# One product for the keys, the softmax scale in the exponential, transposes in two halves and another order: two transformer decoder layers on eight cores

## The chip, the cores and the metric

One Trainium2 chip, all 8 cores. Each core works on 2 of the 16 sequences and shares nothing with the others. The metric is the device time of the slowest core in microseconds (us).

## What is computed

Two layers one after the other, on x of shape (16, 128, 128) with a context of the same shape. Each layer: self-attention, cross-attention to the context, and experts. 16 heads of 8 features; layer 0 has biases and layer norms, layer 1 has masks and RMS norms. Cut to what matters here:

```python
q = (q_in @ wq + bq).reshape(Bq, Sq, H, hd)
k = (k_in @ wk + bk).reshape(Bq, -1, H, hd)
v = (v_in @ wv + bv).reshape(Bq, -1, H, hd)
scores = jnp.einsum('bqhd,bkhd->bhqk', q, k) / np.sqrt(hd).astype(q.dtype)
attn = jax.nn.softmax(scores, axis=-1)
out = jnp.einsum('bhqk,bkhd->bqhd', attn, v).reshape(Bq, Sq, Dm)
return out @ wo + bo
# layer 1, before its softmax
scores = jnp.where(mask[:, None, :, :] == 0, NEG, scores)   # NEG = -65504.0
# experts of layer 0 (8 of them, top 2); layer 1 has silu, 8 experts and a shared one
y = jax.nn.relu(xf @ e_w1[e] + e_b1[e]) @ e_w2[e] + e_b2[e]
out = out + cw[:, e:e + 1] * y
```

## The kernel before

A core's two sequences are called items 0 and 1 (`b`). An item passes through four attention stages (`st` 0 to 3: self and cross of layer 0, self and cross of layer 1), with the experts of layer 0 after stage 1 and those of layer 1 after stage 3. In each of these every token is sent through every expert, and its gate (zero for most) weighs the result.

The order of all work is a table of words, ORDER (line 91). A word is a piece, an item, a stage or layer, and a running number: `s2.1.0.3` is the fourth group of second scores of item 1 in stage 0. Each engine walks through the whole table and does the pieces that it knows, in that order, so an engine that waits in one piece holds all its later ones. Semaphores connect the engines.

One attention stage, piece by piece. `kproj` (TensorE, line 375) makes the keys and the values; `qproj` (393) makes the queries. `kh` (ScalarE, 644) and `ab` (VectorE, 763) split the keys in a rounded high part and a rest; with the weights repeated for each half `a` of the features, the two products of `kproj` hold the same 64 features in both halves of the partitions, and the column LO leaves KHM nonzero in partitions 64 to 127 alone, so that AB comes to hold the high part in partitions 0 to 63 and the rest in 64 to 127. `ka` (VectorE, 777) and `kc` (GpSimd, 1060) multiply AB by masks of heads into A, `kb` (GpSimd, 1083) copies A's high half into KB. `qh`, `qf` (ScalarE, 660), `qa` (VectorE, 796) and `ql` (GpSimd, 1071) do the like for the queries, which are scaled by 1/sqrt(8) there. `s1` (line 406) are rounded scores, from which `mx` (VectorE) takes each row's maximum; `nm`, `nt`, `sc`, `sd` bring its negative back, transposed, as rows of QB. `s2` (453) are the scores in full with the maximum subtracted, `ex` (ScalarE, 683) their exponential into PT, `av` the values weighed by it, `ot0` (VectorE) and `ot1` (ScalarE) copy two halves of that into OT, `tk` (line 499) turns the four blocks of OT by transposition, `nr` divides by the sums, `hb` turns again, `at` copies, `op` is the output projection. `rs` adds the residual and takes moments, `pw` (GpSimd) is the power -1/2, `yn` the normalised tokens, `fm` (518) turns them, `ns` (ScalarE) copies them to XT. In layer 1 the masks come in as one more product in `s1` and `s2`, and `mz`, `cw` with the small tiles CA and CE account for keys whose score is NEG.

The experts: `h` (527) makes 512 hidden values in four products, `hr` the activation (in layer 1 a Tanh on ScalarE and, by `hs`, a product on VectorE), `y` (543) the second product in four, `ad` (VectorE) adds it with its gate.

`w0` to `w3` (lines 352 to 369) are filler products with zeros in WARM, three or so at a time, at places where TensorE would otherwise stand still.

## Time and profile before

| what | us |
|---|---|
| median of three runs | 155.4 (154.94 to 156.11) |
| the profiled execution's own time | 154.76 |
| its span on the slowest core | 152.9 (others from 151.6) |
| TensorE busy | 140.4, 92% of the span |
| VectorE busy | 103.6, 68% |
| ScalarE busy | 76.2, 50% |
| GpSimd busy | 48.7, 32% |

Busy time on TensorE contains the fillers (9.7 us in three groups of line 349). In the names of the profile PE is TensorE, DVE VectorE, ACT ScalarE, POOL GpSimd. A fp32 product of TensorE is recorded as two instructions. An idle time in brackets stands before an instruction, with what ended it; a start minus the start before it tells how long a pipelined instruction held its engine, since recorded durations of neighbours overlap.

### The profile page before, as it was taken

The page shows a single profiled execution, that of the slowest core. Times are in us where ns is not written, and L with a number is a line of the kernel's source. Part 1 is how long each engine was busy: PE and PEld are TensorE (multiplying, and loading weights), DVE is VectorE, ACT ScalarE, POOL GpSimd, SP SyncE. Part 2 cuts the span into 40 slices and gives each one's busy share as a digit, 9 for nine tenths or more (in the row PEclk, how much of TensorE's full clock was granted, in tenths as well). Part 3 has the DMA queues.
Part 4 walks back from the last instruction along what each step waited for, and adds up shares of the span by engine and source line. Part 5 has one row for each costly group of instructions (what it writes and reads, how often), then busy time and mean ns, then how long its engine had stood idle before and what let it go on. Part 6 is the DMA issues. An engine that isn't in the chain of part 4 may idle for free.

```text
span 152.9 us, 3414 instructions; the slowest of 8 cores (151.6 to 152.9 us)
## 1 busy us (share of the span) xinstructions
PE 140.4 (92%) x1218; PEld 116.6 (76%) x1218; DVE 103.6 (68%) x320; ACT 76.2 (50%) x209; POOL 48.7 (32%) x94
## 2 busy tenths in 40 slices
PE   7879899988999999999999849999699999999993
PEld 1546575574579999999986626797379899999993
DVE  0499785967944358555687698775797477647572
ACT  3554467275377566665537605665237433421420
POOL 4487617482730020112702385606330001000000
PEclk9999999999999999999999999999999999999999
DMA  4999999999940000000000000000000000000001
GB/s 124 156 297 284 244 354 234 314 345 319 330 175 2 0 0 4 0 0 0 0 6 0 0 2 4 0 0 4 0 0 0 4 2 0 4 0 0 0 4 34
DMA packets 7088, 12.42 MB, mean 81 GB/s; under 512 B 920, under 2 KB 2080, under 8 KB 7072
## 3 DMA queue, kind: packets, MB, share of 16 engines
q1 hardware_dynamic: 6784, 12.13, 27.3%
q8 instruction: 10, 0.16, 0.4%
q10 hardware_dynamic: 288, 0.08, 0.2%
q14 instruction: 6, 0.05, 0.1%
HBM read 12.07 MB, written 0.13 MB: 80 GB/s over the span
## 4 chain that ended last, share of the span: by engine, by line
PE 69%; DVE 15%; issue 7%; DMA 3%; POOL 2%; ACT 2%; ACTq 0%; POOLq 0%
PE SC L539 20%; PE TB L559 11%; PE OB L559 10%; DVE MX L805 5%; PE SC L481 4%; PE SC L483 3%; DMA CV<-consts 3%; PE SC L426 3%; PE OB L494 3%; PE TB L506 2%; PE SC L349 2%; PE SC L494 2%; DVE QA L799 2%; PE SC L478 1%; PE TB L450 1%
## 5 line engine op out<-in xcount | busy, mean ns | idle before, releaser
L1106 POOL TENSOR_TENSOR RD<-RE,EXPN 128x1 f32<-128x1 f32 x12 | 6.6, 552 | 55.8 <-DVE RE L876 28.6
L721 ACT ACTIVATE HT<-SC,CV 128x128 f32<-128x128 f32 x64 | 18.3, 369 | 11.6 <-PE SC L539 6.0
L685 ACT ACTIVATE PT<-SC 128x512 f32<-128x512 f32 x32 | 18.7, 597 | 9.6 <-PE SC L483 9.3
L481 PE MATMUL SC<-QA,A 128*128 128x256 f32 x64 | 20.8, 349 | 0.4 <-DVE QB L829 0.3
L726 ACT ACTIVATE HT<-SC 128x512 f32<-128x512 f32 x18 | 10.5, 597 | 17.5 <-PE SC L539 13.6
L990 DVE SCALAR_TENSOR_TENSOR HT<-HT,SC 128x512 f32<-128x512 f32 x18 | 12.2, 686 | 9.3 <-ACT HT L726 9.2
L539 PE MATMUL SC<-XT,W1b 128*128 128x128 f32 x144 | 18.3, 275 | 0.0
L805 DVE TENSOR_REDUCE MX<-SC 128x4 f32<-128x512 f32 x24 | 16.1, 687 | 2.3 <-PE SC L426 1.8
L539 PE MATMUL SC<-XT,W1a 128*128 128x128 f32 x128 | 17.3, 278 | 0.0
L539 PEld LDWEIGHTS SC<-XT,W1b 128*128 128x128 f32 x144 | 17.2, 192 | 0.0
L483 PE MATMUL SC<-QB,KB 128*128 128x256 f32 x64 | 16.5, 281 | 0.0
L539 PEld LDWEIGHTS SC<-XT,W1a 128*128 128x128 f32 x128 | 15.6, 192 | 0.6 <-issue 0.2
L1067 POOL TENSOR_SCALAR A<-AB,CV 128x256 fp32r<-128x256 f32 x24 | 11.7, 506 | 11.8 <-DVE AB L772 5.9
L481 PEld LDWEIGHTS SC<-QA,A 128*128 128x128 f32 x64 | 12.2, 191 | 2.3 <-issue 1.7
L426 PE MATMUL SC<-A,QA 128*128 128x512 f32 x24 | 11.9, 531 | 1.8 <-issue 1.2
L483 PEld LDWEIGHTS SC<-QB,KB 128*128 128x128 f32 x64 | 12.1, 189 | 0.4
L559 PE MATMUL TB<-W2b,HT 128*128 128x128 f32 x80 | 10.2, 275 | 0.0
L559 PEld LDWEIGHTS TB<-W2b,HT 128*128 128x128 f32 x80 | 9.6, 192 | 0.0
L799 DVE TENSOR_SCALAR QA<-QH,CV 128x256 fp32r<-128x256 f32 x16 | 7.8, 527 | 2.2 <-ACT QH L665 2.2
L1007 DVE SCALAR_TENSOR_TENSOR X<-OB,G,X 128x128 f32<-128x128 f32 x16 | 5.5, 348 | 5.5 <-PE OB L559 5.0
L1088 POOL TENSOR_SCALAR KB<-A 64x1024 fp32r<-64x1024 f32 x8 | 8.6, 1069 | 1.7 <-DVE A L784 1.3
L559 PE MATMUL OB<-W2a,HT 128*128 128x128 f32 x64 | 8.5, 276 | 0.0
(149 smaller groups left out, 284.6 us busy)
## 6 DMA issues: line engine op xcount, KB each, us to landing
W1b<-w SPq DMA_DIRECT2D x9, 256.0 KB, 7.2
W2b<-w SPq DMA_DIRECT2D x9, 256.0 KB, 9.6
W1a<-w SPq DMA_DIRECT2D x8, 256.0 KB, 7.2
W2a<-w SPq DMA_DIRECT2D x8, 256.0 KB, 8.1
WA<-att_w SPq DMA_DIRECT2D x3, 384.0 KB, 10.3
RV<-rows SPq DMA_DIRECT2D x1, 548.0 KB, 7.4
MI<-masks SPq DMA_DIRECT2D x1, 512.0 KB, 9.7
WA<-att_w SPq DMA_DIRECT2D x2, 192.0 KB, 3.5
```

The lines of the kernel that those rows point to most:

```text
L426: pe.matmul(o[:], QA[b][:, a, j, :], A[b][:, a], start=st < 2, stop=True, skip_group_check=True).then_inc(s1[b], 1)
L481: pe.matmul(half, A[b][:, a, 2 * c2 + cc, :], QA[b][:, a], start=st < 2, stop=False, skip_group_check=True)
L483: i = pe.matmul(half, KB[b][:, a, 2 * c2 + cc, :], QB[b][:, a], start=False, stop=True, skip_group_check=True)
L539: i = pe.matmul(SC[x % 2][b][:, c * S:(c + 1) * S], W1[l][:, e, c * 128:(c + 1) * 128], XT[(1, 4)[l]][b][:], start=True, stop=True)
L559: i = pe.matmul(y_bank(b, x), HT[x % 2][b][:, c, :], W2[l][:, e, c, :], start=c == 0, stop=c == HC - 1, skip_group_check=True)
L685: act.activation(PT[b][:, u, :], s2_bank(b, u)[:], ACT.Exp).then_inc(ex[b], 1)
L721: i = act.activation(HT[x % 2][b][:, c, :], SC[x % 2][b][:, c * S:(c + 1) * S], ACT.Relu, bias=B1[:, e, c:c + 1])
L726: act.activation(HT[x % 2][b][:].rearrange("p c t -> p (c t)"), SC[x % 2][b][:], ACT.Tanh, scale=0.5).then_inc(th[b], 1)
L799: i = dve.tensor_scalar(QA[b][:, :, j, :], QH[b][:], col(QM + j), None, ALU.mult)
L805: dve.tensor_reduce(MX[b][:, a, j, :], s1_bank(b, g)[:].rearrange("p (c k) -> p c k", c=CS), AX.X, ALU.max).then_inc(mx[b], 1)
L990: dve.scalar_tensor_tensor(HT[x % 2][b][:].rearrange("p c t -> p (c t)"), HT[x % 2][b][:].rearrange("p c t -> p (c t)"), 1.0, SC[x % 2][b] ...
L1067: i = pool.tensor_scalar(A[b][:, :, c, :], AB[b][:], col(CM + c), 1.0, ALU.mult, ALU.mult)
```

## The change

- The keys are one product of 128 columns instead of two: all 128 features lie across the partitions. Half `h` has its high part in its own partitions (`hi_rows`), written by ScalarE straight into AB, and its rest is written by VectorE into the other 64 partitions (`lo_rows`). KHM and its weights' repetition are gone; `kh` and `ab` are two instructions on 64 partitions each in every stage (in stages 2 and 3 they were one of 256 columns). A stage's weights are 5 instead of 6 blocks of 128 columns.
- `kb` is two copies of 64x512, and the second reads partitions 64 to 127 and writes 0 to 63. Each waits for the one before.
- The scale 1/sqrt(8) is taken from the queries and given to the exponential; the constants that are compared with scores are divided by it. The four small instructions that scaled biases into CB at the start go.
- CA is one instruction for both halves instead of two (stages 2 and 3).
- `tk` is two pieces, `tk0` (waits for `ot0`) and `tk1` (waits for `ot1`), of two transpositions each.
- ORDER is another order of the same pieces, with the same fillers.

```diff
-                for a in range(2):
-                    i = pe.matmul(SC[0][b][:, a * S:(a + 1) * S], WA[st][:, KW + a * D:KW + (a + 1) * D],
-                                  kv_of(b, st), start=True, stop=True)
-                i.then_inc(kp[b], 1)
+                pe.matmul(SC[0][b][:, 0:S], WA[st][:, KW:KW + D], kv_of(b, st), start=True,
+                          stop=True).then_inc(kp[b], 1)
...
-                    pe.wait_ge(kb[b], st + 1)
+                    pe.wait_ge(kb[b], 2 * st + 2)
...
-            def token_major(b, st):
-                pe.wait_ge(ot0[b], st + 1)
-                pe.wait_ge(ot1[b], st + 1)
...
-                for u in range(4):
+            def token_major(b, st, half):
+                if half == 0:
+                    pe.wait_ge(ot0[b], st + 1)
...
+                else:
+                    pe.wait_ge(ot1[b], st + 1)
+                for u in (2 * half, 2 * half + 1):
                     i = pe.transpose(TB[b][:, u * S:(u + 1) * S], OT[b][:, u, :], ID)
...
-            for a in range(2):
-                act.activation(CB[:, 4 * a:4 * a + 2], col(key_bias(a, 0), 2), ACT.Copy,
-                               scale=col(LO)).then_inc(c_act, 1)
-                act.activation(CB[:, 4 * a + 2:4 * a + 4], col(query_bias(a, 0), 2), ACT.Copy,
-                               scale=SCALE).then_inc(c_act, 1)
-            act.wait_ge(c_act, 5)
...
-                if st < 2:
-                    for h in range(2):
-                        i = act.activation(KHM[b][:, h, :], SC[0][b][:, h * S:(h + 1) * S],
-                                           ACT.Identity, scale=col(LO),
-                                           bias=CB[:, 4 * st + h:4 * st + h + 1])
-                else:
-                    i = act.activation(KHM[b][:].rearrange("p a t -> p (a t)"),
-                                       SC[0][b][:, 0:2 * S], ACT.Copy, scale=col(LO))
+                for h in range(2):
+                    r = hi_rows(h)
+                    if st < 2:
+                        i = act.activation(AB[b][r, h, :], SC[0][b][r, 0:S], ACT.Identity,
+                                           bias=CV[r, key_bias(st):key_bias(st) + 1])
+                    else:
+                        i = act.activation(AB[b][r, h, :], SC[0][b][r, 0:S], ACT.Copy)
...
-                act.activation(PT[b][:, u, :], s2_bank(b, u)[:], ACT.Exp).then_inc(ex[b], 1)
+                act.activation(PT[b][:, u, :], s2_bank(b, u)[:], ACT.Exp,
+                               scale=SCALE).then_inc(ex[b], 1)
...
-                if st < 2:
-                    for h in range(2):
-                        i = dve.scalar_tensor_tensor(AB[b][:, h, :], SC[0][b][:, h * S:(h + 1) * S],
-                                                     col(key_bias(st, h)), KHM[b][:, h, :],
-                                                     ALU.add, ALU.subtract)
-                else:
-                    i = dve.tensor_tensor(AB[b][:].rearrange("p a t -> p (a t)"),
-                                          SC[0][b][:, 0:2 * S],
-                                          KHM[b][:].rearrange("p a t -> p (a t)"), ALU.subtract)
+                for h in range(2):
+                    r, o = hi_rows(h), lo_rows(h)
+                    if st < 2:
+                        i = dve.scalar_tensor_tensor(AB[b][o, h, :], SC[0][b][r, 0:S],
+                                                     CV[r, key_bias(st):key_bias(st) + 1],
+                                                     AB[b][r, h, :], ALU.add, ALU.subtract)
+                    else:
+                        i = dve.tensor_tensor(AB[b][o, h, :], SC[0][b][r, 0:S], AB[b][r, h, :],
+                                              ALU.subtract)
...
-                pool.tensor_scalar(KB[b][0:HALF].rearrange("p a c t -> p (a c t)"),
-                                   A[b][0:HALF].rearrange("p a c t -> p (a c t)"), 1.0, 1.0,
-                                   ALU.mult, ALU.mult).then_inc(kb[b], 1)
+                for h in range(2):
+                    if h:
+                        pool.wait_ge(kb[b], 2 * st + 1)
+                    pool.tensor_scalar(KB[b][0:HALF, h].rearrange("p c t -> p (c t)"),
+                                       A[b][hi_rows(h), h].rearrange("p c t -> p (c t)"), 1.0, 1.0,
+                                       ALU.mult, ALU.mult).then_inc(kb[b], 1)
+                pool.wait_ge(kb[b], 2 * st + 2)
```

Of ORDER, two rows around the second block of item 1 (the rest reads likewise):

```diff
-ot1.0.0 s1.1.0.1 s1.1.0.2 ot0.0.0 mx.1.0.1 tk.0.0 nm.1.0.0 ql.1.0 nt.1.0.0 nr.0.0 mx.1.0.2 w2.1.0
-s1.1.0.3 sd.1.0.0 hb.0.0 sc.1.0.0 kproj.0.1 at.0.0 kh.0.1 mx.1.0.3 nm.1.0.1 op.0.0 s2.1.0.0
+ot0.0.0 s1.1.0.1 ot1.0.0 s1.1.0.2 mx.1.0.1 x0.0 tk0.0.0 nm.1.0.0 tk1.0.0 kproj.0.1 nr.0.0 ql.1.0
+nt.1.0.0 w2.1.0 s1.1.0.3 mx.1.0.2 hb.0.0 sc.1.0.0 sd.1.0.0 at.0.0 mx.1.0.3 w3.0.0 nm.1.0.1 op.0.0
```

On TensorE, from item 0's transpositions (`tk`, L506) of stage 0 to item 1's second shift rows (`nt.1.0.1`, the last L450), the kernel before does this. L387 and L390 are `kproj.0.1`, L511 `hb.0.0`, L515 `op.0.0`, L349 the fillers.

```order
39 L506 MATMUL TB<-CV,OT 128x128 x4
40 L450 MATMUL TB<-CV,NM 128x128
41 L349 MATMUL SC_1<-WARM 128x512 x2
42 L426 MATMUL SC_1<-A,QA 128x512
43 L511 MATMUL OB<-CV,AN 128x128
44 L387 MATMUL SC_0<-CF,WA 128x128 x2
45 L390 MATMUL SC_0<-WA,CF 128x128
46 L515 MATMUL OB<-WA,AT 128x128
47 L481 MATMUL SC_1<-QA,A 128x256
48 L483 MATMUL SC_1<-QB,KB 128x256
51 L349 MATMUL TB<-WARM 128x512 x3
52 L450 MATMUL TB<-CV,NM 128x128
```

And the changed one (L392 and L394 are now `kproj.0.1`, L355 the fillers, L454 the shift rows):

```order
39 L512 MATMUL TB<-CV,OT 128x128 x4
40 L392 MATMUL SC_0<-CF,WA 128x128
41 L394 MATMUL SC_0<-WA,CF 128x128
42 L454 MATMUL TB<-CV,NM 128x128
43 L355 MATMUL SC_1<-WARM 128x512 x2
44 L430 MATMUL SC_1<-A,QA 128x512
45 L517 MATMUL OB<-CV,AN 128x128
46 L355 MATMUL TB<-WARM 128x512 x3
47 L521 MATMUL OB<-WA,AT 128x128
48 L485 MATMUL SC_1<-QA,A 128x256
49 L487 MATMUL SC_1<-QB,KB 128x256
52 L454 MATMUL TB<-CV,NM 128x128
```

The key products went ahead of the first shift rows, and the three fillers from behind the first second-scores group to before the output projection.

On TensorE, item 1's first scores of stage 2 around `fm.0.3` (L520, the transposition of item 0's tokens), before. L425 is the product with the mask.

```order
228 L425 MATMUL OB<-MA,IDB 128x512
229 L426 MATMUL OB<-A,QA 128x512
230 L520 MATMUL OB<-CV,YN 128x128
231 L425 MATMUL SC_1<-MA,IDB 128x512
232 L426 MATMUL SC_1<-A,QA 128x512
233 L450 MATMUL TB<-CV,NM 128x128
```

And now, with L526 for `fm.0.3`:

```order
227 L429 MATMUL OB<-MA,IDB 128x512
228 L430 MATMUL OB<-A,QA 128x512
229 L429 MATMUL SC_1<-MA,IDB 128x512
230 L430 MATMUL SC_1<-A,QA 128x512
231 L526 MATMUL OB<-CV,YN 128x128
232 L454 MATMUL TB<-CV,NM 128x128
```

The fourth scores group went ahead of `fm.0.3`.

On GpSimd, the last stage of both items: L1088 is KB, L1106 the power, L1067 `kc`, L1075 and L1079 QL and QB. Before:

```order
57 L1067 TENSOR_SCALAR A<-AB,CV 128x2x128 x4
58 L1075 TENSOR_TENSOR QL<-QF,QH 64x256
59 L1079 TENSOR_SCALAR QB<-QL,CV 64x2x128 x2
60 L1088 TENSOR_SCALAR KB<-A 64x1024
61 L1106 TENSOR_TENSOR RD<-RE,EXPN 128x1
62 L1067 TENSOR_SCALAR A<-AB,CV 128x2x128 x4
63 L1088 TENSOR_SCALAR KB<-A 64x1024
64 L1106 TENSOR_TENSOR RD<-RE,EXPN 128x1
```

And now (L1089 is KB, L1108 the power, L1065 `kc`):

```order
57 L1065 TENSOR_SCALAR A<-AB,CV 128x2x128 x4
58 L1089 TENSOR_SCALAR KB<-A 64x512 x2
59 L1073 TENSOR_TENSOR QL<-QF,QH 64x256
60 L1077 TENSOR_SCALAR QB<-QL,CV 64x2x128 x2
61 L1108 TENSOR_TENSOR RD<-RE,EXPN 128x1
62 L1065 TENSOR_SCALAR A<-AB,CV 128x2x128 x4
63 L1108 TENSOR_TENSOR RD<-RE,EXPN 128x1
64 L1089 TENSOR_SCALAR KB<-A 64x512 x2
```

KB is two instructions; item 0's comes ahead of QL, and item 1's behind the second power.

## Rows read from the trace of the kernel before

**Rows 1.** The chain of waits, shares by engine (the page's part 4).

```profile
PE 69%; DVE 15%; issue 7%; DMA 3%; POOL 2%; ACT 2%; ACTq 0%; POOLq 0%
```

**Rows 2.** Busy us and instructions by stretch; then granted clock, DMA share, GB/s.

```profile
9.18:44.16 34.98, 32.20 (x276) 21.97 (x277) 27.15 (x73) 19.09 (x48) 21.40 (x39) 1.00 0.98 296
44.16:84.20 40.04, 40.04 (x367) 37.17 (x365) 25.32 (x96) 24.95 (x85) 7.56 (x13) 1.00 0.02 6
84.20:112.70 28.50, 23.75 (x198) 17.22 (x198) 22.62 (x67) 12.52 (x33) 14.65 (x25) 1.00 0.01 1
112.70:150.66 37.96, 37.74 (x354) 37.03 (x353) 25.19 (x76) 14.90 (x30) 0.55 (x1) 1.00 0.01 2
```

**Rows 3.** Timeline, the start: start us, us, what, count [idle before, releaser].

```profile
5.55 0.30 ACT L634 ACTIVATE CB<-CV 128x2 f32<-128x2 f32 x1 [2.40 <-DMA CV<-consts]
5.62 0.69 DVE L761 CAST KB<-CV 64x1024 fp32r<-64x1024 f32 x1 [4.71 <-DMA CV<-consts]
...
6.25 0.81 ACT L652 ACTIVATE KHM<-SC,CB,CV 128x128 fp32r<-128x128 f32 x2
...
6.96 0.62 ACT L665 ACTIVATE QH<-TB,CB 128x128 fp32r<-128x128 f32 x2
...
7.10 0.61 DVE L768 SCALAR_TENSOR_TENSOR AB<-SC,CV,KHM 128x128 fp32r<-128x128 f32 x2 [0.46 <-ACT KHM L652]
...
9.18 0.73 PE L426 MATMUL SC<-A,QA 128*128 128x512 f32 x2 [0.59 <-DVE A L784]
```

**Rows 4.** Timeline of TensorE and VectorE, stage 0 of item 1.

```profile
19.83 0.39 PE L390 MATMUL SC<-WA,CF 128*128 128x128 f32 x2
20.05 0.44 PE L515 MATMUL OB<-WA,AT 128*128 128x128 f32 x2
...
20.81 0.82 PE L349 MATMUL TB<-WARM 128*128 128x512 bf16 x3
21.47 0.27 PE L450 MATMUL TB<-CV,NM 128*128 128x128 f32 x1
...
20.55 0.17 DVE L813 TENSOR_SCALAR NM<-MX 128x8 fp32r<-128x8 f32 x1
```

**Rows 5.** Timeline of TensorE and VectorE, stage 1 of item 1.

```profile
32.60 0.82 PE L349 MATMUL SC<-WARM 128*128 128x512 bf16 x3
33.26 0.61 PE L402 MATMUL TB<-XT,WA 128*128 128x128 f32 x4
...
34.56 1.45 DVE L799 TENSOR_SCALAR QA<-QH,CV 128x256 fp32r<-128x256 f32 x2 [1.37 <-ACT QH L665]
```

**Rows 6.** Timeline of TensorE around `fm.0.3`.

```profile
91.41 0.33 PE L520 MATMUL OB<-CV,YN 128*128 128x128 f32 x1 [0.96 <-DVE YN L922]
...
92.02 0.27 PE L450 MATMUL TB<-CV,NM 128*128 128x128 f32 x1
```

**Rows 7.** Groups by line and shape: count, busy us, mean ns, idle before.

```profile
L1088 POOL TENSOR_SCALAR KB<-A 64x1024 fp32r<-64x1024 f32 x8 | 8.6, 1069 | 1.7 <-DVE A L784 1.3 <-POOL A L1067 0.2
L1079 POOL TENSOR_SCALAR QB<-QL,CV 64x256 fp32r<-64x256 f32 x16 | 7.5, 481 | 0.8
L794 DVE COPY VA<-SC 128x128 f32<-128x128 f32 x8 | 2.3, 285 | 1.9 <-PE SC L390 1.8
L656 ACT ACTIVATE KHM<-SC,CV 128x256 fp32r<-128x256 f32 x4 | 1.9, 478 | 1.2 <-PE SC L387 1.2
L772 DVE TENSOR_TENSOR AB<-SC,KHM 128x256 fp32r<-128x256 f32 x4 | 1.7, 420 | 0.2
L822 DVE TENSOR_SCALAR CA<-NM 128x8 f32<-128x8 f32 x8 | 1.6, 195 | 0.3
L695 ACT ACTIVATE AT<-OB 128x128 f32<-128x128 f32 x4 | 1.1, 278 | 1.3 <-PE OB L511 1.0
```

**Rows 8.** Timeline, stage 3, by engine: GpSimd, TensorE, VectorE, TensorE.

```profile
104.86 1.84 POOL L1067 TENSOR_SCALAR A<-AB,CV 128x256 fp32r<-128x256 f32 x4
...
105.98 0.63 PE L506 MATMUL TB<-CV,OT 128*128 128x128 f32 x4 [0.18 <-DVE OT L835]
...
108.09 0.60 DVE L799 TENSOR_SCALAR QA<-QH,CV 128x256 fp32r<-128x256 f32 x2
...
109.69 0.38 PE L425 MATMUL SC<-MA,IDB 128*128 128x512 bf16 x1
```

More of the change, by code:

```diff
@@ new lines @@
+sc.0.2.0 ql.0.2 ad.1.0.6 nt.0.2.1 ad.1.0.7 kb.0.2 s2.0.2.0 sc.0.2.1 j1.1.0 pw.1.2 ex.0.2.0
+s2.0.2.1 sd.0.2.1 s2.0.2.2 ex.0.2.1 s2.0.2.3 mz.0.2 j2.1.0 cw.0.2 av.0.2.0 ex.0.2.2 av.0.2.1
+av.0.2.2 ex.0.2.3 av.0.2.3 ot1.0.2 pw.1.3 yn.1.2 ot0.0.2 fm.1.2 ns.1.2 tk0.0.2 tk1.0.2 kproj.1.2
+nr.0.2 qproj.1.2 kh.1.2 va.1.2 kproj.0.3 ab.1.2 qh.1.2 kc.1.2 kh.0.3 hb.0.2 at.0.2 op.0.2 qf.1.2
+qa.1.2 ka.1.2 rs.0.2 s1.1.2.0 mx.1.2.0 s1.1.2.1 s1.1.2.2 ql.1.2 s1.1.2.3 pw.0.4 mx.1.2.1 yn.0.3
+fm.0.3 nm.1.2.0 mx.1.2.2 ab.0.3 nt.1.2.0 kb.1.2 sd.1.2.0 ns.0.3 sc.1.2.0 qproj.0.3 mx.1.2.3
```

160 lines of the change are left out of this document (79 added, 81 removed).

## The prediction

> **What bounds the kernel now.** I read the chain that ended last first. TensorE holds 69% of it and VectorE 15%; no other compute engine matters [rows 1]. Then I cut the span at five places and read busy time by stretch [rows 2]. In 44.16 to 84.20 us (experts of layer 0) TensorE is busy for all 40.04 us, and in 112.70 to 150.66 us (experts of layer 1) for 37.74 of 37.96: there only a removed TensorE instruction shortens anything. In 9.18 to 44.16 us it is idle for 34.98 - 32.20 = 2.8 us and VectorE works 27.15 us, and in 84.20 to 112.70 us it is idle for 28.50 - 23.75 = 4.75 us and VectorE works 22.62 us. In these attention stretches the two items lean on each other: VectorE's chain (keys, masked queries, row maxima, norms) decides when TensorE may go on. Before 9.18 us the chain is constants, keys, masks [rows 3]. So the kernel is a relay, and the work removed from TensorE counts in full only in the second and third kind of place. The granted clock is 1.00 in every stretch [rows 2].
>
> **Sum, part by part.** The profiled execution spans 152.9 us and took 154.76 us, 0.6 below the median of the three runs, 155.4. I sum changes against the former and put the total on the latter.
>
> *The start.* Now four small ScalarE instructions on CB run before the first keys, from 5.55 us to 6.25 us, and then the keys' pair takes 0.81 us [rows 3]. They go, so ScalarE can start at about 5.55. Its pair then has no scale column, as the queries' pair has none, which takes 0.62 [rows 3]; I take 0.65, bounds 0.62 and 0.81. VectorE does not gain all of it: its cast of the picks runs 5.62 to 6.31 [rows 3], then the values' copy, 0.29 [rows 7], so the keys' split starts at about 6.65 instead of 7.10. It is as long as before, since the element count per partition is the same. The order puts `ka` ahead of `qa`, but the first scores need both. They started at 9.18 [rows 3] and should start near 8.7: -0.45.
>
> *Key products.* A 128x128 fp32 product is two instructions, and such a pair starts at 19.83 and the work behind it at 20.05, so one product is 0.22 us [rows 4]. Eight fall away, 1.8 us. `kproj.0.2` lies in the solid stretch: -0.22. `kproj.1.3` and `kproj.0.1` count with the stretches below. The two at the start, `kproj.1.2` and `kproj.0.3` stand before waits that VectorE ends; I count nothing for them. DMA: 64 KB less per stage; only the first load is waited for, and the keys there wait for the constants anyway, so nothing.
>
> *Up to 44 us.* In the first order block TensorE did `kproj.0.1` after `hb`, and 0.66 us of filler (three WARM products, 20.81 to 21.47) before the second shift rows of item 1, which started at 21.47 [rows 4]. VectorE had written their input, NM, by 20.72 (20.55 + 0.17) [rows 4]. Now `kproj.0.1` stands in the wait before 18.45 and the filler beside the wait for AT. `nt.1.0.1` can go 0.5 us earlier, and with it the second exponential. Not all of it arrives, because the exponentials after it also wait for the norm that begins with `op.0.0`, which keeps its time: -0.3. Next, three fillers (32.60 to 33.26) stood before `qproj.1.1`, whose result QA waits for 1.37 us [rows 5]. They now stand after the second pair of scores. The exponential ahead of the queries on ScalarE limits the gain to 0.2; with keys pairs shorter by 0.16 (0.81 against 0.65) I take -0.4 for the second half.
>
> *84 to 92 us.* Here the VectorE row is full. The keys' split of stages 2 and 3 is one 128x256 instruction of 0.42 us and becomes two of 128 columns. The nearest row, a 128-column copy from PSUM, is 0.285, so two are 0.57: +0.15 [rows 7]. Bounds: 0.42 (no change) and 2 x 0.42. ScalarE's copy goes from 0.478 to twice 0.278 less overlap, 0.5: even [rows 7]. The two transposes that need only OT0 can go before OT1 is there, as 0.18 us of wait at 105.98 suggests the size [rows 8]: -0.2. Sum about -0.05.
>
> *92 to 112.7 us.* TensorE waits 0.96 us for YN before `fm.0.3` (91.41) and only then does the fourth scores group; the shift rows behind it start at 92.02 [rows 6], 0.61 us later, of which the transposition is some 0.15 and the group the rest. The new order does that group inside the wait: -0.45. `kproj.1.3`: -0.22. The halves of `tk.0.3`: -0.2. Four CA instructions of 0.195 us [rows 7] go on VectorE, against four splits of +0.15 and a `va.0.3` of 0.29 moved ahead of `nm.1.2.1`: even. Sum -0.85 (0.45 + 0.22 + 0.2, rounded). `ab.1.3` now runs after `ot0.0.3` instead of in VectorE's free time at 102, so GpSimd's four `kc.1.3` (1.84 us from 104.86 before) end at about 108.2 instead of 106.7 [rows 8]. The scores wait for them, but QA (to 108.69), the out projection and a filler stood there till 109.69 [rows 8], so I cost it nothing; without that cover it is 1.5 us.
>
> *GpSimd's KB.* One 64x1024 instruction of 1.07 us becomes two of 512 columns, each with a wait for its own end. Between 0.48 (256 columns) and 1.07 a line gives 0.68 [rows 7]; two and their waits make about 1.5, +0.45, eight times. Bounds per block: +0.07 and +1.25. The next piece on GpSimd is mostly QL, then the second scores. In the first block, as an estimate: the split ends near 7.3, `kc` 1.1 later, KB 1.5 later, QL and QB (twice 0.48 of it) 1.7 later, at 11.6; the second scores want them at about 11.8. Elsewhere GpSimd has gaps. Hidden, by under 0.2 us in the first block; past that each 0.1 us per half is 0.2 us on the path.
>
> *112.7 us to the end.* Same instructions. The last output of item 1 now stands three pieces behind its hidden product, 1.8 us, against 0.60 + 0.69 for Tanh and SiLU: no cost.
>
> Exponential with scale, bias read straight from CV: same shapes, nothing. Sum: -0.45 - 0.22 - 0.3 - 0.4 - 0.05 - 0.85 = -2.3 us. On 155.4 this gives **153.1 us**, -1.5%.
>
> **A rule weighed.** The trace shows QA's pair at 0.60 us while GpSimd stood still (108.09), and at 1.45 us while it worked (34.56) [rows 5, 8]. More GpSimd time (8 x 0.45 = 3.6 us) therefore means more slow VectorE instructions where both run. Where GpSimd's KB falls beside `qa` or `ka`, each microsecond more can cost one; the order puts at most three of the eight blocks there (stages 0 and 1), and the row's 1.45 already holds a whole KB, so I add nothing and leave it to rival C. The Trainium skill, SBUF — State Buffer, section "Who interferes with whom", says that VectorE's two-port forms and GpSimd take an exclusive lock on a shared port pair, and that the loser waits out the whole instruction. By that rule, with all of the added GpSimd time against VectorE's path, the sum would be -2.3 + 3.6 = +1.3, 156.7 us; by the rows it stays -2.3, since most KB blocks run while VectorE reads PSUM or waits.
>
> **The rivals.**
> - *A, the time removed from TensorE turns into waits.* For it: VectorE's and GpSimd's work hardly shrinks, and 7.5 us of TensorE idle time stand in the attention stretches already. Then the start (-0.45), `kproj.0.2` (-0.22) and `kproj.1.3` remain, less 0.2 of new waits: 154.7 us. Against it: two of the places moved were fillers or work behind a wait.
> - *B, the new order closes more.* All 1.8 us of products count, the start 0.45, and a third of the 4.75 us idle in 84 to 112.7, 1.5 us: 151.7 us. For it: nearly every place of the order moved, and I followed only those that end a wait; against it: VectorE is busy 22.6 of 28.5 us there.
> - *C, GpSimd's longer KB holds VectorE.* At the upper bound a block takes 2.3 us, +1.25, and eight give 10 us; if 0.4 of it meets `qa`, `ka` or QL on the path, +4.0 - 2.3 = +1.7: 157.1 us. It decides from about +0.7 us a block, where its cost equals the gain. For it: the copies of the second half move data from partitions 64 to 127 into 0 to 63, which no row shows. Against it: a 1024-column block took 1.07 in all.
>
> **How the numbers follow.** Forecast (152.3 to 153.9) 0.44; A (153.9 to 155.6) 0.30; B (under 152.3) 0.17; C and all that costs like it (over 155.6) 0.09. The forecast leads A because two of its terms, the start and the scores in the wait for YN, come from work that demonstrably stands in front of something. To leave out 2 in 10 I cut half of B and most of C: 151.3 to 155.6. A change of under 1% (1.55 us) is about what a measurement of this kernel can't tell from none; the edge is 153.85. Faster: 0.44 + 0.17 less 0.01 of the forecast's edge, 0.60; same: A's 0.30, that edge, and 0.03 of C below 156.95, 0.34; slower: the other 0.06.
>
> **What would show it.** First scores at 8.6 to 8.9 us; `nt.1.0.1` without a filler ahead; h.0.0.0 at 43.0 to 43.4 instead of 44.16; the layer 0 expert stretch 0.2 us shorter; the keys' pair on ScalarE near 0.65 and the split near 0.57; a KB block at 1.3 to 1.6 us; the wait before `fm.0.3` near 0.5; the hidden product after the last norm of item 0 at 110.4 instead of 112.7; after it the same 38 us. Wrong if KB's halves exceed 1 us, if a wait of over 0.5 us for KB, QL or `kc.1.3` stands before scores, if `nm.1.2.1` is late, or if the gaps in the expert stretches are no longer near zero.

## The result and the profile after

The changed kernel takes 153.43 us in the median of four runs (153.11 to 154.82), the one before 155.45 us beside it: 0.9888 of its time, 95% interval 0.985 to 0.9925. A second comparison, of seven runs, gave 153.53 against 155.46 us: 0.9904 (0.9871 to 0.9937). So the gain is 1.0 to 1.1% by the ratios; the medians differ by 2.0 and 1.9 us, of the 2.3 forecast. All counts and times here leave out three runs, of 170 us and more, in which some of the cores stood at a mean clock of 0.9 or less.

The page of the changed kernel gives the execution (core 5, span 151.3 us), here the chain of waits, shares by engine [rows 1]:

```profile
PE 75%; DVE 16%; issue 3%; DMA 2%; ACT 1%; POOL 1%; DVEq 0%; POOLq 0%
```

Busy time between the same five events as in [rows 2] (first scores, first hidden product of layer 0, `fm.1.2`, first hidden product of layer 1, end of the last output):

```profile
8.94:43.13 34.19, 32.04 (x273) 21.23 (x271) 26.79 (x72) 18.57 (x48) 21.36 (x42) 1.00 0.99 296
43.13:82.93 39.80, 39.48 (x368) 37.13 (x364) 24.92 (x96) 24.81 (x86) 7.60 (x14) 1.00 0.03 10
82.93:111.11 28.18, 24.01 (x192) 16.58 (x192) 23.01 (x68) 12.97 (x36) 14.14 (x26) 1.00 0.01 1
111.11:149.10 37.99, 37.78 (x354) 37.03 (x353) 24.32 (x76) 14.57 (x30) 1.69 (x4) 1.00 0.01 3
```

TensorE's idle time fell from 2.8 to 2.15 us in the first stretch and from 4.75 to 4.17 us in the third. In the second it rose from 0 to 0.32 us. VectorE is nearly as busy as before: 99.0 us over the four stretches instead of 100.3.

For the experiments a finer yardstick is of use. The length between two events on TensorE's timeline comes out within a few hundredths of a us on nearly all eight cores of a profile; the start of the first scores does not, since it hangs on when inputs arrive. The medians over eight cores, in us (s1, s2: first scores and second scores of item 0, stage 0; h0, h1: first hidden product of layer 0 and 1; fm: `fm.1.2`; q: `s1.1.2.0`; end: the end of the last output):

```
kernel                      s1    s1-s2  s2-h0  h0-fm  fm-q   q-h1   h1-end
before                      8.46  3.15   31.80  39.71  5.03   23.79  37.73
changed                     8.20  3.10   30.91  39.80  4.91   23.30  37.78
changed code, old order     8.11  3.44   32.23  39.49  5.09   24.16  37.73
old code, new order         8.84  3.15   31.30  40.04  4.79   23.78  37.78
before, KB in two           8.54  3.43   31.77  39.71  5.03   23.66  37.73
ka behind qa                8.51  3.42   30.87  39.80  4.91   23.29  37.79
both key products           8.40  3.10   30.93  40.01  4.92   23.41  37.79
KB's half on ScalarE        8.29  4.17   30.98  39.73  4.91   23.22  37.79
transpositions whole        8.48  3.09   30.92  39.80  5.10   24.27  37.79
va earlier                  8.23  3.09   30.91  39.80  4.91   24.07  37.78
va earlier, KB held         8.36  3.09   30.91  39.80  4.91   23.22  37.78
filler                      8.42  3.11   30.92  39.80  4.91   23.28  37.79
filler, va earlier, held    8.56  3.09   30.92  39.80  4.91   23.20  37.79
changed, once more          8.20  3.10   30.90  39.80  4.92   23.87  37.79
```

The changed kernel wins 0.89 us before the experts of layer 0, 0.12 behind them and 0.49 in stages 2 and 3, and loses 0.09 and 0.05 in the experts. The last line's 23.87 is taken up below.

The two attention stretches can be cut finer, at the transpositions of the normalised tokens (`fm`), again medians over eight cores:

```
stretch             before  changed  code alone  order alone  KB in two
s2 to fm.0.0        10.70   10.10    10.69       10.41        10.52
fm.0.0 to fm.1.0     9.00    8.61     8.67        8.75         8.61
fm.1.0 to fm.0.1    10.78   11.14    11.56       11.06        11.32
fm.0.1 to h0         1.32    1.07     1.32        1.07         1.31
q to fm.0.3          2.50    2.23     2.45        2.52         2.18
fm.0.3 to fm.1.3    14.07   14.37    14.83       13.97        14.61
fm.1.3 to h1         7.22    6.70     6.87        7.28         6.87
```

The gain is uneven: up to `fm.1.0` the changed kernel wins 0.99 us, from there to h0 it loses 0.11 again; in stages 2 and 3 both kernels are level at `fm.1.3` (16.6 us behind q), and the whole half microsecond is won behind it.

### The profile page after: what moved, and what is told of

Same layout as the page of the kernel before. It is cut to its first block, busy times and chain, and to the rows that moved or that the text cites. A ratio compares the mean times of both kernels' runs of the same rounds, so it can differ in the third digit from the quotient of the medians.

```text
span 151.3 us, 3380 instructions; the slowest of 8 cores (150.0 to 151.3 us)
## 1 busy us (share of the span) xinstructions
PE 140.6 (93%) x1202; PEld 116.1 (77%) x1202; DVE 103.1 (68%) x320; ACT 74.9 (49%) x209; POOL 50.0 (33%) x102
## 4 chain that ended last, share of the span: by engine, by line
PE 75%; DVE 16%; issue 3%; DMA 2%; ACT 1%; POOL 1%; DVEq 0%; POOLq 0%
PE SC L545 21%; PE TB L565 10%; PE OB L565 9%; DVE MX L801 6%; PE SC L485 4%; PE SC L487 3%; PE OB L498 3%; PE SC L430 3%; DMA XF<-x_feat 2%; PE SC L355 2%; PE TB L512 2%; PE SC L498 2%; PE TB L406 2%; PE SC L482 1%; PE OB L526 1%
## 5 line engine op out<-in xcount | busy, mean ns | idle before, releaser
L1108 POOL TENSOR_TENSOR RD<-RE,EXPN 128x1 f32<-128x1 f32 x12 | 6.6, 551 | 50.2 <-DVE RE L874 25.3
L1065 POOL TENSOR_SCALAR A<-AB,CV 128x256 fp32r<-128x256 f32 x24 | 11.5, 493 | 13.8 <-DVE AB L769 9.7
L1089 POOL TENSOR_SCALAR KB<-A 64x512 fp32r<-64x512 f32 x16 | 10.0, 622 | 2.4 <-DVE A L780 1.3
L795 DVE TENSOR_SCALAR QA<-QH,CV 128x256 fp32r<-128x256 f32 x16 | 7.2, 489 | 4.0 <-ACT QH L664 2.1
L698 ACT ACTIVATE XT<-OB,CV 128x128 f32<-128x128 f32 x10 | 4.1, 406 | 9.7 <-PE OB L526 9.7
L565 PE MATMUL TB<-W2a,HT 128*128 128x128 f32 x64 | 8.5, 275 | 0.0
```

Of the source, the lines that this page charges most:

```text
L565: i = pe.matmul(y_bank(b, x), HT[x % 2][b][:, c, :], W2[l][:, e, c, :], start=c == 0, stop=c == HC - 1, skip_group_check=True)
L1065: i = pool.tensor_scalar(A[b][:, :, c, :], AB[b][:], col(CM + c), 1.0, ALU.mult, ALU.mult)
L1089: pool.tensor_scalar(KB[b][0:HALF, h].rearrange("p c t -> p (c t)"), A[b][hi_rows(h), h].rearrange("p c t -> p (c t)"), 1.0, 1.0, ALU.mult ...
```

## Code and order apart

**Changed code in the old order.** Only the names change:

```diff
-tk.0.0
+tk0.0.0 tk1.0.0    (and so for all eight)
```

> The changed kernel's rewriting (one key product, AB in place, scale in the exponential, CA merged, two-piece KB, two-part transposes, no CB instructions) with the order of the kernel before; each transposition piece is its two halves in a row. My sum, term by term: what needs no reordering is the start (0.25 of the 0.45 predicted, by the traces), products in busy places 0.2 to 0.4, shorter keys pairs 0.1 to 0.2, transposes 0.1 to 0.2: together 0.6 to 1.1 us faster than before. Rival 'rewriting is everything, the order only repairs': 1.6 us or more. Rival 'the order is everything': within 0.3 us of before.

Measured: 156.33 us, 1.0041 of before (1.0017 to 1.0065), where I had expected 0.6 to 1.1 us less than before. By itself the rewriting loses: +0.29, +0.43, -0.22, +0.06 and +0.37 us in the stretches from s1 to h1.

**Old code in the new order** (each `tk` where `tk1` stands).

> The code of the kernel before with the new order; the transpositions are one piece where the second half stands. If the parts simply add, it is faster than before by what the rewriting alone leaves of the 2.0 us, 0.7 to 1.2 us. The stretch from the second scores of the first stage to the first hidden product should be at least 0.5 us shorter than before (30.9 us in the changed kernel, 31.7 to 31.8 before), since fillers and queries moved there. Rival 'the order fits only the rewritten code': no faster than before.

Measured: 154.62 us, 0.9946 (0.9927 to 0.9966): -0.50 us from s2 to h0, +0.33 in the experts of layer 0, -0.24 before q. The stretches from s1 on sum to +0.9 us for the code alone, -0.4 for the order alone and -1.4 for both. The two alone would make a loss of 0.6; 2.0 us come only where both meet. That the order fits the new lengths is my reading of this; these two runs show the sum, not which pieces fit.

## The products

**Two key products instead of one,** the second's result unused:

```diff
+                pe.matmul(SC[0][b][:, S:2 * S], WA[st][:, KW:KW + D], kv_of(b, st), start=True,
+                          stop=True)
```

> The changed kernel with a second, unused key product ahead of each key product, so TensorE does eight products of 0.22 us more. It prices the removed products. If removed TensorE time counts wherever it is (rival B): +1.8 us over the changed kernel. My reading: it counts in the solid stretch and in stage 3 of item 1 and hardly elsewhere: +0.4 to +0.9 us. Rival A (all of it turns into waits): under +0.3 us.

Measured: 153.66 us, 0.9863 (0.9828 to 0.9898), some 0.2 us over the changed kernel's medians and under my 0.4 to 0.9. Of 1.8 us of products, 0.21 show in the experts of layer 0, 0.11 in stages 2 and 3 and 0.02 before h0. In the attention stretches the removed product became nearly all waiting time, as rival A has it. The start, which these stretches leave out, pays too: on five of the eight cores the constants came before the second product had ended, and there VectorE's split began 1.30 to 1.48 us behind the cast instead of 1.05. Over all runs a core at full clock took 151.05 us instead of 150.6. The whole times still can't be told apart; the clock, below, may be why.

## The start and GpSimd's KB

**The kernel before with KB in two halves.**

```diff
-                pool.tensor_scalar(KB[b][0:HALF].rearrange("p a c t -> p (a c t)"), ...
+                for h in range(2):
+                    if h:
+                        pool.wait_ge(kb[b], 2 * st + 1)
+                    pool.tensor_scalar(KB[b][0:HALF, h].rearrange("p c t -> p (c t)"), ...
```

> The kernel before with one edit: GpSimd's copy KB of the lower rows is made as two copies of 64x512 with a wait between them (as the change makes it) instead of one of 64x1024 (1069 ns); everything else, the order too, is as before. The rewriting alone (the changed code in the old order) took 0.8 us more than the kernel before, by stages +0.29 (first scores to second scores), +0.43 (to the first hidden product), -0.22 (expert stretch), +0.37 (the last stretch of attention). Theory P (the longer block of GpSimd is the cost): KB's pair takes 1.3 to 1.4 us, so most of that comes back here: first to second scores +0.25 to 0.35 us (3.15 to about 3.45), the next stretch +0.2 to 0.5, the last stretch +0.1 to 0.4, in all 156.0 to 156.4 us. Theory Q (the loss is from the keys' halves on ScalarE and VectorE, at 0.74 and 0.71 us a pair, and from their standing in an order made for other lengths): KB's split is hidden but for the first block, +0.25 at most, and the whole is at 155.4 to 155.7 us.

Measured: 155.57 us, 0.9999 (0.9982 to 1.0016). From s1 to s2 it is +0.28 us, elsewhere -0.13 to 0. So on balance the longer block is paid in the first block alone, and the other 0.8 us (0.43 and 0.37) of the changed code's loss in the old order have another source. I did not separate it: the keys' halves and the transpositions' halves are left. The even balances elsewhere hide gains beside losses: 0.39 us are won between `fm.0.0` and `fm.1.0` and 0.54 lost behind it, 0.54 lost between `fm.0.3` and `fm.1.3` and 0.35 won behind it. So two short copies can also shorten a stretch in which VectorE works beside GpSimd; for the last of these the rows further down show how.

**`ka` behind `qa`,** everything else as changed:

```diff
-ka.0.0 kc.0.0 qf.0.0 w0.0.0 qa.0.0
+kc.0.0 qf.0.0 w0.0.0 qa.0.0 ka.0.0
```

> The changed kernel with one row moved: VectorE makes the first keys by head (ka.0.0) behind the masked queries (qa.0.0), as in the old order, instead of ahead of them. The prediction had called this row's place irrelevant. Theory P (GpSimd's KB, the low queries and the second scores of the first block follow ka): first scores start where they do now (8.20 us), but first to second scores go from 3.10 to about 3.4 us (the rewriting in the old order had 3.44), and since block 1's work fills part of that wait, the whole gets 0.1 to 0.3 us longer: 153.5 to 153.7 us. Theory Q (irrelevant, as predicted): 3.10 within 0.05, the whole 153.4 us.

Measured: 153.94 us, 0.9888 (0.986 to 0.9917); s1 to s2 3.42 instead of 3.10 us. GpSimd's row in the changed kernel, core 1, then in this one, core 7 (a duration with x2 spans both instructions):

```profile
6.00 1.03 POOL L1065 TENSOR_SCALAR A<-AB,CV 128x256 fp32r<-128x256 f32 x2 [0.36 <-DVE AB L765]
7.19 1.42 POOL L1089 TENSOR_SCALAR KB<-A 64x512 fp32r<-64x512 f32 x2 [0.16 <-POOL A L1065]
```

```profile
6.63 1.04 POOL L1064 TENSOR_SCALAR A<-AB,CV 128x256 fp32r<-128x256 f32 x2 [0.35 <-DVE AB L764]
8.16 1.32 POOL L1088 TENSOR_SCALAR KB<-A 64x512 fp32r<-64x512 f32 x2 [0.49 <-DVE A L779]
```

With `ka` first, KB starts 0.16 us behind GpSimd's own A, without a wait for VectorE; with `ka` last it waits 0.49 us for VectorE's A. That is why KB's two halves cost the changed kernel nothing there. But the first scores pay. VectorE's row from the arrival of the constants, changed kernel, core 1:

```profile
4.05 0.69 DVE L757 CAST KB<-CV 64x1024 fp32r<-64x1024 f32 x1 [3.13 <-DMA CV<-consts]
4.77 0.29 DVE L790 COPY VA<-SC 128x128 f32<-128x128 f32 x1
5.10 0.72 DVE L765 SCALAR_TENSOR_TENSOR AB<-SC,CV,AB 64x128 fp32r<-64x128 f32 x2
5.85 0.84 DVE L780 TENSOR_SCALAR A<-AB,CV 128x256 fp32r<-128x256 f32 x2
6.62 0.82 DVE L795 TENSOR_SCALAR QA<-QH,CV 128x256 fp32r<-128x256 f32 x2
```

The same of the kernel before, core 5:

```profile
4.45 0.69 DVE L761 CAST KB<-CV 64x1024 fp32r<-64x1024 f32 x1 [3.54 <-DMA CV<-consts]
...
5.92 0.61 DVE L768 SCALAR_TENSOR_TENSOR AB<-SC,CV,KHM 128x128 fp32r<-128x128 f32 x2 [0.46 <-ACT KHM L652]
6.45 0.61 DVE L799 TENSOR_SCALAR QA<-QH,CV 128x256 fp32r<-128x256 f32 x2
6.97 0.98 DVE L784 TENSOR_SCALAR A<-AB,CV 128x256 fp32r<-128x256 f32 x2
```

The split begins 1.05 us behind the cast, before 1.47: 0.42 gained, as forecast. But it holds VectorE for 0.75 us instead of 0.53, and the two pairs behind it take 1.59 instead of 1.50; VectorE ends 3.39 us behind the cast instead of 3.50. Then the scores begin 0.25 us behind QA (7.69 us, or 3.64 behind the cast), where they began 0.05 us behind A before (3.56) and do so again with `ka` behind `qa` (3.43 on three of its cores, more on the other five). Why the scores follow QA later than A I can't say from the rows. From the cast to the second scores the changed kernel takes 6.74 us, the one before 6.71: **the start gained nothing.** That s1 stands 0.26 us earlier comes from the constants, which were there at 4.56 us in the median instead of 4.83. They scatter: the medians of the eleven profiles of the changed code lie between 4.41 and 4.92 us, those of the three of the old code between 4.76 and 4.88. Whether the smaller weights bring the constants earlier these runs don't separate. On three cores of the kernel before and two of the changed one the second scores came 7.1 to 7.2 us behind the cast.

**KB's second half on ScalarE.**

```diff
+                elif name == "kb":     # ScalarE: KB[0:64, 1] from A[64:128, 1]
+                    keys_again(b, *of)
```

> The changed kernel with the second of KB's two copies (64x512, partitions 64 to 127 to partitions 0 to 63) made by ScalarE beside GpSimd's first; GpSimd's time for KB falls from 1.31-1.41 us to about 0.65, ScalarE gets eight copies of an estimated 0.55 to 0.7 us (the exponentials, 128x512, take 597 ns). Theory P (GpSimd's long copies are what still holds the attention blocks, by its own length and by slowing VectorE's small operations beside it): the 0.4 us that the last attention stretch still lacks comes back in part: that stretch 22.9 to 23.2 instead of 23.30, first to second scores 3.10 to about 2.8, 152.5 to 153.2 us. Theory Q (ScalarE stands on the chain between scores and softmax and its copies queue there): the same stretches get 0.3 to 0.6 us longer each, 153.8 to 154.8 us.

Measured: 154.56 us, 0.9932 (0.991 to 0.9953). One copy takes 0.63 us on ScalarE. It wins 0.07 us in the experts of layer 0 and 0.08 from q to h1 and loses 0.07 before h0, but s1 to s2 is 4.17 us: ScalarE does the copy ahead of item 1's keys, those are late, and TensorE waits 0.70 us for NM. It is theory Q's mechanism, and dearer than it said, but in one place.

## The transpositions and the small maxima

**Transpositions whole:** `tk0` does nothing, `tk1` waits for both copies and does all four.

> The changed kernel with the four transpositions of the heads in one piece again, behind both copies (tk0 does nothing, tk1 all four); the prediction gave the halves 0.2 us before 112.7 us. Theory P (the halves are worth what the prediction says, since TensorE would wait for ScalarE's copy of the second pair of heads in stage 3 of item 0, then do four transpositions in 0.48 us instead of two in 0.24): stages 0 and 1 +0.1 to 0.3 us, the last attention stretch +0.1 to 0.3, in all 153.6 to 153.9 us. Theory Q (VectorE, which takes the transposed heads, is busy with other work then, so nothing moves): every stretch within 0.05 us, 153.4. The stretch of the experts (39.80) stays in both, since the item's transpositions there have TensorE's other work around them.

Measured: 155.34 us, 0.9969 (0.9942 to 0.9995), far more than I expected. TensorE's row of this kernel, core 3, at both places in stages 2 and 3:

```profile
82.13 0.63 PE L510 MATMUL TB<-CV,OT 128*128 128x128 f32 x4 [0.22 <-ACT OT L684]
...
103.92 0.63 PE L510 MATMUL TB<-CV,OT 128*128 128x128 f32 x4 [0.33 <-ACT OT L684]
```

Both waits are absent in the changed kernel. The first costs 0.19 us (fm to q). Behind the second, `fm.1.3` to h1 takes 6.87 us instead of 6.70 on three cores, where VectorE's AN takes 0.29 us, and 7.14 on four others, where AN takes 0.57 us while GpSimd works. So beside the 0.19 the halves are worth 0.17 us there, or 0.44 where AN meets GpSimd badly without them. Over all runs the cores at full clock are 0.8 us longer than the changed kernel's (151.4 against 150.6), and 51 of 96 stood at a lower clock (next section), another 0.8 us longer. Together that makes the 1.9 us plausible; I have no run that splits it.

**`va.0.3` ahead of `rs.0.2`,** so that it no longer delays the second negated maxima:

```diff
-qa.1.2 ka.1.2 rs.0.2 s1.1.2.0
+qa.1.2 ka.1.2 va.0.3 rs.0.2 s1.1.2.0
```

> The changed kernel with one word of the order moved: va.0.3 (a 0.28 us copy on VectorE) back ahead of rs.0.2, where the kernel before had it, instead of between qa.0.3 and nm.1.2.1. In the changed trace TensorE waits 0.41 us for that NM. If the late NM costs what the wait shows: the stretch from the first scores of item 1 in stage 2 to the first hidden product of layer 1 gets 0.2 to 0.3 us shorter (23.3 us in the changed kernel). If VectorE's queue is the limit wherever va.0.3 stands: no change, below 0.1 us.

Measured: 154.57 us, 0.9934 (0.9907 to 0.9962); q to h1 is 24.06 to 24.17 us on all cores instead of 23.30, where I had expected it 0.2 to 0.3 shorter. VectorE's and GpSimd's timelines show where, here of this kernel and then of the changed one, core 1 of both:

```profile
88.80 0.28 DVE L919 TENSOR_SCALAR YN<-X,RD 128x128 f32<-128x128 f32 x1
89.00 0.65 DVE L812 TENSOR_SCALAR NM<-MX,MF 128x8 fp32r<-128x8 f32 x1
...
88.30 1.31 POOL L1088 TENSOR_SCALAR KB<-A 64x512 fp32r<-64x512 f32 x2
```

```profile
88.31 0.28 DVE L920 TENSOR_SCALAR YN<-X,RD 128x128 f32<-128x128 f32 x1
88.50 0.22 DVE L813 TENSOR_SCALAR NM<-MX,MF 128x8 fp32r<-128x8 f32 x1
...
87.85 1.36 POOL L1089 TENSOR_SCALAR KB<-A 64x512 fp32r<-64x512 f32 x2
```

KB's halves take 0.61 us each and stand 0.7 apart. In the changed kernel NM (8 columns) comes at 88.50, just as the second half is due, goes first, and that half takes 0.66 us instead of 0.61. With `va` moved, the half starts first, at about 89.0, and NM lasts 0.65 us, until 89.65; KB ends at 89.61.

**The same, with KB held** until this NM is written:

```diff
+                if b == 1 and st == 2:
+                    pool.wait_ge(nm[b], 2 * st + 1)
```

> The kernel with va.0.3 ahead of rs.0.2, which took 0.76 us more than the changed kernel in the last attention stretch (24.07 instead of 23.30) while the negated maxima NM.1.2.0, 8 columns, took 0.65 us instead of 0.22 beside GpSimd's KB; and one wait more: GpSimd begins KB of item 1, stage 2, only when that NM is written. It starts about 1 us later for it. Theory P (VectorE and GpSimd cannot work side by side there, and GpSimd's copies were in the way of the small operations): NM.1.2.0 is back at 0.16 to 0.23 us, the stretch is 23.0 to 23.4 us, and the whole 153.1 to 153.5. Theory Q (the loss is from VectorE's order itself, va standing ahead of the head's chain, or KB is itself what the second scores wait for): the stretch stays at 23.8 us or above, since KB's end is now late as well; 154.0 us or more.

```profile
89.37 0.23 DVE L812 TENSOR_SCALAR NM<-MX,MF 128x8 fp32r<-128x8 f32 x1
...
89.79 1.31 POOL L1090 TENSOR_SCALAR KB<-A 64x512 fp32r<-64x512 f32 x2 [1.08 <-DVE NM L812]
```

Measured (core 0 above): NM 0.23 us again, q to h1 23.22 us, 154.29 us in all, 0.9916 (0.9882 to 0.9949). KB starts 1.08 us late, and the stretch is none the longer for it. So 0.85 us of this stretch hung on which of two engines came first by some hundredths. The whole, expected at 153.1 to 153.5 us, did not follow: 21 of 40 cores stood at a lower clock, three of them in the profile, with 23.31 to 23.59 us. The Trainium skill, SBUF — State Buffer, section "Who interferes with whom", has it that VectorE's two-port forms and GpSimd lock a shared port pair and the loser waits out the other's whole instruction. The trace agrees here: NM's 0.65 us ends 0.04 us behind KB's half.

## The clock

Over all 65 runs of the kernel before, 137 of 520 cores had a mean granted clock of 0.989 or a little less instead of 1.00 and were 1.1 us longer. The changed kernel had 11 of 32 such cores, 0.75 us longer, though its profiled execution had none. One profile shows where: `ka` behind `qa`, core 1, then core 0, busy us by stretch (the clock is the third figure from the right).

```profile
84.00:87.00 3.00, 1.15 (x8) 0.60 (x6) 2.89 (x8) 1.18 (x5) 2.26 (x4) 1.00 0.00 0
87.00:91.00 4.00, 3.66 (x13) 1.77 (x12) 3.74 (x11) 0.64 (x2) 2.34 (x5) 0.57 0.00 0
91.00:95.00 4.00, 3.60 (x29) 2.36 (x27) 3.54 (x9) 2.34 (x6) 3.72 (x7) 1.00 0.00 2
```

```profile
87.00:91.00 4.00, 2.62 (x12) 1.10 (x10) 3.90 (x12) 0.04 (x1) 3.81 (x7) 1.00 0.00 0
```

Inside it, on core 1, the level is 0.50, 1.2 GHz instead of 2.4:

```profile
88.00:90.00 2.00, 2.00 (x7) 1.09 (x6) 1.85 (x5) 0.00 (x0) 1.34 (x3) 0.50 0.00 0
```

TensorE's timeline on that core:

```profile
85.00 0.49 PE L520 MATMUL OB<-WA,AT 128*128 128x128 f32 x2 [0.66 <-ACT AT L690]
86.68 0.39 PE L428 MATMUL SC<-MA,IDB 128*128 128x512 bf16 x1 [1.20 <-DVE A L779]
86.72 0.58 PE L429 MATMUL SC<-A,QA 128*128 128x512 f32 x1
87.15 0.60 PE L428 MATMUL SC<-MA,IDB 128*128 128x512 bf16 x1
87.19 0.98 PE L429 MATMUL SC<-A,QA 128*128 128x512 f32 x1
```

TensorE waited 0.66 us and then 1.20 us, and right behind that a product takes 0.98 us instead of 0.58. The stretch q to h1 was 24.03 us there against 23.28. In the other profiles with such a core the low level began at 87 to 90 us too, or at 107 to 109 us, and, where it costs nothing, behind the last product. No profile of the kernel before has such a core; in the same code with KB in two it began at 108.4 us, and q to h1 took 24.72 instead of 23.66.

**Filler in that wait:** three matmuls of zeros.

```diff
-rs.0.2 s1.1.2.0
+rs.0.2 w1.1.2 s1.1.2.0
```

> The changed kernel with three matmuls of zeros (128x512, about 0.22 us each) on TensorE in the wait of 1.20 us ahead of the first scores of item 1, stage 2, which now begin at 87.84 us. Over all executions so far a core's mean granted clock stood at 0.989 instead of 1.000 in 11 of 32 cores of the changed kernel, in 11 of 32 of the one with ka behind qa, but in none of 32 of the one with the second key product; in the profile of the former two cores show where: 0.50 from 87 or 88 to 91 us, right behind that wait, and that stretch took 24.0 instead of 23.28 us. Theory P (the wait, longer now that TensorE has less to do ahead of it, lets the clock fall on some cores, and the slowest core of eight pays it in most executions): with the filler no core or nearly none is at 0.989, the last attention stretch is 23.3 on all cores, and the median is 0.2 to 0.5 us below the changed kernel's 153.43, at 152.9 to 153.2 us. Theory Q (the lowered clock comes at random and has nothing to do with the wait): a third of the cores still show it, and the median is 153.3 to 153.8.

```profile
87.50 0.81 PE L354 MATMUL SC<-WARM 128*128 128x512 bf16 x3
88.86 0.39 PE L428 MATMUL SC<-MA,IDB 128*128 128x512 bf16 x1 [0.55 <-DVE A L779]
```

Measured (core 2 above): no core of 48 lowered, q to h1 between 23.27 and 23.33 us on all eight. The time is 153.74 us, 0.9858 (0.9829 to 0.9886), and not the 152.9 to 153.2 expected.

**Filler, `va` earlier and KB held.**

> The filler as in the run before, with va.0.3 ahead of rs.0.2 and GpSimd's KB of item 1, stage 2, held until the negated maxima are written. Without the filler that pair had the shortest last attention stretch (23.20 us on the cores at full clock, 23.31 to 23.59 on three others) but 21 of its 40 cores were at a lower clock. Theory P: with the filler they are at 1.000, the stretch is 23.2 us on all, 0.1 under the changed kernel's, and the whole is at 152.8 to 153.1 us, the shortest so far. Theory Q (the lowered clock is of the order, not of the wait): a third or more of the cores show it and the whole stays at 153.6 to 154.3.

Measured: none of 48 lowered, where the pair without the filler had 21 of 40; q to h1 23.20 us; 153.81 us, 0.9858 (0.9828 to 0.9888), where 152.8 to 153.1 was expected.

**The changed kernel again.**

> The changed kernel itself once more, in more rounds, since it had only four runs and the kernel with the filler (0.9858 of the kernel before, interval 0.9829 to 0.9886) isn't told apart from its 0.9888 (0.985 to 0.9925). Theory P (the wait ahead of item 1's scores lets the clock fall on a third of the cores, at 0.75 us each, and the slowest of eight pays it in most runs): 20 to 45% of the cores are again at 0.989, the ratio to the kernel before is 0.988 to 0.991, and the filler's gain of 0.2 to 0.5 us is real. Theory Q (the filler takes the lowered clock away, but what ends last is the core whose inputs arrived late, lowered or not): the share of cores at 0.989 is the same, but the ratio is 0.985 to 0.987, as with the filler.

Measured: 22 of 56 cores lowered (five of eight in its profile, hence 23.87 in the table), 153.53 us, 0.9904. That filling this wait keeps the clock up is shown: 33 of 88 cores without the filler, 0 of 48 with it. That the whole gets faster is not shown: the ratios 0.9858 against 0.9888 and 0.9904 overlap, and the medians, 153.74 and 153.81 against 153.43 and 153.53 us, point the other way. A core at full clock takes 150.6 to 150.7 us with the filler and without. The slowest of eight cores ends the kernel, and often it is one whose first scores came late: in the filler's profile s1 stood between 7.72 and 9.88 us, and the clock takes 0.75.

The counts of all kernels, beside the wait before q in their profiles:

```
kernel                                        wait, us   cores lowered
filler; filler, va earlier, held              0.55       0 of 48; 0 of 48
both key products; old code, new order        0.81       0 of 32; 1 of 72
before; before, KB in two                     1.03       137 of 520; 10 of 72
changed (both comparisons)                    1.20       33 of 88
ka behind qa; KB's half on ScalarE            1.20       11 of 32; 12 of 32
va earlier; va earlier, KB held               1.20       41 of 80; 21 of 40
transpositions whole                          1.33       51 of 96
changed code, old order                       1.63       33 of 72
```

So a longer wait there can cost twice. It need not: with `va` earlier three lowered cores took 24.07 to 24.17 us like the others, since TensorE waited for NM there anyway. The table fits that the removed products bring so little, since with them no core fell; but these kernels differ in other things and other waits too, and only the filler tests the wait by itself.

## Why the prediction was right, and where not

The forecast, 153.1 us and faster, held; the sum was 0.3 to 0.4 us too good, with errors in both directions.

- **The start, -0.45: failed.** The four instructions on CB do go and the split begins 0.42 us sooner. The step said the split was as long as before because the elements per partition are the same; it took 0.72 us instead of 0.61. And it called the place of `ka` irrelevant. Putting it first costs the first scores 0.2 us and saves 0.32 behind them. From constants to second scores: +0.03. The step on the key products counted nothing for the two at the start; put back, the first one delays the split by 0.25 to 0.43 us where the constants come early.
- **`kproj.0.2`, -0.22: the size was right** (-0.22 with the code alone, 0.21 when doubled), but the stretch grew by 0.09. The new order costs it 0.33, part of it a logits product moved behind h0, part this wait of TensorE, in a stretch that had none [rows 2]:

```profile
80.09 0.38 PE L482 MATMUL SC<-MA,IDB 128*128 128x512 bf16 x1 [0.27 <-DVE QB L827]
```

- **Up to 44 us, -0.7: measured -0.89** (s2 to h0), but not half and half. The first place gave more than its 0.3: the second shift rows of item 1 stand 1.1 us earlier than at 21.47 [rows 4] (0.24 of it from the start), and `fm.0.0` comes 0.60 us sooner behind s2. Another 0.39 stands between `fm.0.0` and `fm.1.0`, where the step named nothing; KB in two halves alone gave as much. The second place did its work, but nothing of it is left at the end: QA waits less than its 1.37 us [rows 5] and the first scores behind it stand 3.66 us behind `fm.1.0` instead of 4.05; then TensorE waits for the negated maxima, and from `fm.1.0` to h0 the changed kernel takes 0.11 us more:

```profile
20.38 0.30 PE L454 MATMUL TB<-CV,NM 128*128 128x128 f32 x1
...
33.52 0.97 DVE L795 TENSOR_SCALAR QA<-QH,CV 128x256 fp32r<-128x256 f32 x2 [1.02 <-ACT QH L661]
...
37.78 0.33 PE L454 MATMUL TB<-CV,NM 128*128 128x128 f32 x1 [0.71 <-DVE NM L809]
```

- **84 to 92 us, -0.05: measured -0.12.** The halves of the transpositions there are worth 0.19, as estimated (0.2); the split takes 0.59 us (forecast 0.57).
- **92 to 112.7 us, -0.85: measured -0.49.** The scores group stands in YN's wait as forecast: the wait before `fm.0.3` is 0.17 us instead of 0.96, and `fm.0.3` comes 0.27 us sooner behind q. Then the step forgot what stands next, as the changed kernel's TensorE shows:

```profile
90.07 0.33 PE L526 MATMUL OB<-CV,YN 128*128 128x128 f32 x1 [0.17 <-DVE YN L920]
...
90.95 0.68 PE L406 MATMUL TB<-XT,WA 128*128 128x128 f32 x4 [0.41 <-ACT XT L698]
91.84 0.38 PE L482 MATMUL SC<-MA,IDB 128*128 128x512 bf16 x1 [0.21 <-DVE QB L827]
...
94.19 0.33 PE L454 MATMUL TB<-CV,NM 128*128 128x128 f32 x1 [0.41 <-DVE NM L813]
```

Three new waits, 1.03 us, for XT, QB and NM. The last is the one named as a sign of error, `nm.1.2.1` behind QA's pair (1.10 us) and `va.0.3`; the sum had called these moves even. At `fm.1.3` nothing is left of the 0.27, nor of the 0.11 that `kproj.1.3` gave of its 0.22. All that was won stands behind `fm.1.3`, 0.52 us, equal on all eight cores. The halves of `tk.0.3` account for 0.17 of it (forecast 0.2). Most of the rest is something that the step did not name: before, VectorE's AN ran beside GpSimd's KB in one piece and took 0.69 us; now it takes 0.39. The run with KB in two and nothing else changed shows the same, AN 0.34 us and the stretch behind `fm.1.3` 0.35 us shorter. Before (core 7), then changed (core 5):

```profile
107.28 0.69 DVE L859 TENSOR_TENSOR AN<-OW,RS 128x128 f32<-128x128 f32 x1
...
106.79 1.04 POOL L1088 TENSOR_SCALAR KB<-A 64x1024 fp32r<-64x1024 f32 x1
```

```profile
106.09 0.39 DVE L857 TENSOR_TENSOR AN<-OW,RS 128x128 f32<-128x128 f32 x1
...
105.41 1.90 POOL L1065 TENSOR_SCALAR A<-AB,CV 128x256 fp32r<-128x256 f32 x4 [1.37 <-DVE AB L769]
```

So nothing of the -0.45 that led this sum is in the -0.49 that came, and the agreement as far as it goes is luck.
- **KB, "hidden, by under 0.2 us in the first block".** The block takes 1.31 to 1.42 us, near the 1.5 estimated. In the first block it is hidden because of `ka` first, the very move I dismissed; without it, it costs 0.28 to 0.32 us.
- **Rival A** describes the products nearly truly: of 1.8 us, 0.34 show from s1 on and some tenths at the start. **Rival C**'s mechanism exists, but on an 8-column instruction and not on `qa`: 0.77 us from one meeting. In the changed order that meeting falls out well. **Rival B** gave the sign of the first half.
- What I did not see at all is the clock. The profiled execution of before had 1.00 everywhere, and I took that for the kernel; a quarter of its cores in other executions had not.

So the range held, but the sum came right in part by luck: one term brought nothing, two named places lost their gain to the next wait, and what made up for them stood in places that the sum did not name.
